# A gated delta-rule layer on one core: the loop body takes two neighbouring chunks at a time, in another order on every engine and with other PSUM banks

**Profiler page.** How to read it: one execution, slowest core, us unless ns; L and a number is a source line. 1 busy time by engine, 2 the same in 40 slices (tenths; PEclk the granted TensorE clock), 3 DMA queues, 4 the chain that set the end, 5 groups by cost and what they waited for, 6 DMA issues and landing times. The chain is left out here.

```text
span 3725.1 us, 195058 instructions
## 1 busy us (share of the span) xinstructions
PE 3292.6 (88%) x77978; PEld 2742.6 (74%) x77978; DVE 2605.8 (70%) x5465; ACT 2677.6 (72%) x5548; POOL 2301.4 (62%) x3558
## 2 busy tenths in 40 slices
PE   5699999999999999999999999999999999999775
PEld 4577777777777777777777777777777777777643
DVE  6677777777777777777777777777777777777453
ACT  2577777777777777777777777777777777777553
POOL 2456666666666666666666666666666666666345
PEclk9789999999999999999999999999999999999777
DMA  2223223232323232323323232323233232323111
GB/s 59 52 61 64 62 62 67 57 67 56 69 56 70 58 66 58 66 59 64 64 60 64 60 67 57 71 57 67 61 63 64 60 65 59 65 59 70 42 34 46
DMA packets 911057, 226.12 MB, mean 61 GB/s; under 512 B 820128, under 2 KB 894112, under 8 KB 911008
## 3 DMA queue, kind: packets, MB, share of 16 engines
q1 hardware_dynamic: 910848, 224.91, 28.8%
q0 software_dynamic: 160, 0.53, 0.0%
HBM read 169.73 MB, written 55.58 MB: 60 GB/s over the span
## 5 line engine op out<-in xcount | busy, mean ns | idle before, releaser
L852 DVE SCALAR_TENSOR_TENSOR cv<-ps,w_kq,cv 128x512 f32<-128x512 f32 x768 | 575.5, 749 | 417.1 <-ACT cv L719 403.5
L852 DVE SCALAR_TENSOR_TENSOR cv<-ps,w_v,cv 128x512 f32<-128x512 f32 x768 | 575.4, 749 | 153.0 <-ACT cv L719 134.9
L1016 POOL TENSOR_TENSOR accT<-accT,X 128x512 f32 (+1 forms) x128 | 163.3, 1276 | 530.2 <-ACT Y L817 530.2
L502 PE MATMUL ps<-xnT,w_kq 128*128 (+1 forms) x1024 | 325.7, 442 | 74.6 <-DVE cv L852 69.0
L502 PE MATMUL ps<-xnT,w_v 128*128 (+1 forms) x1024 | 335.2, 453 | 15.2 <-DVE cv L852 15.0
L1007 POOL TENSOR_TENSOR Sg<-S,tabR 128x512 f32<-128x512 f32 x256 | 333.8, 1323 | 0.0
L976 POOL TENSOR_TENSOR sc<-tabP,sc 128x8 f32<-128x8 f32 x128 | 26.3, 206 | 497.5 <-DVE sc L867 497.5
L765 ACT ACTIVATE Vt<-ps,sc 128x128 f32<-128x128 f32 x1024 | 278.8, 384 | 54.8 <-PE ps L571 54.8
L706 PE MATMUL ps<-wo_s,oo 128*128 128x128 f32 x2048 | 305.6, 309 | 1.2 <-issue 1.2
L967 POOL TENSOR_TENSOR Lm<-k_all,tabP 128x512 f32<-128x512 f32 x256 | 277.2, 1102 | 30.5 <-POOLq L182 30.5
L706 PEld LDWEIGHTS ps<-wo_s,oo 128*128 128x128 f32 x2048 | 280.8, 220 | 14.5 <-issue 1.7
(11 more groups left out here) (197 smaller groups left out, 8542.9 us busy)
## 6 DMA issues: line engine op xcount, KB each, us to landing
ex<-scrG SPq DMA_DIRECT2D x256, 128.0 KB, 2.9
scrN<-Nd SPq DMA_DIRECT2D x256, 128.0 KB, 2.6
Z<-scrZ SPq DMA_DIRECT2D x256, 128.0 KB, 3.2
X<-scrX SPq DMA_DIRECT2D x512, 64.0 KB
w_kq<-wtab SPq DMA_DIRECT2D x128, 132.0 KB, 2.2
w_v<-wtab SPq DMA_DIRECT2D x128, 132.0 KB, 2.5
wo_s<-wo SPq DMA_DIRECT2D x128, 128.0 KB, 2.8
NS<-scrN SPq DMA_DIRECT2D x128, 64.0 KB, 2.6
```

Of the source, the lines that this page charges most:

```text
L502: last = nc.tensor.matmul(pj[:, 4 * g:4 * g + 4, 0:CW], w[:, (j % 2) * P:(j % 2 + 1) * P], xnT3[:, 4 * g:4 * g + 4, bass.ds((n % NC) * C, ...
L852: nc.vector.scalar_tensor_tensor(cv4[:, j], pj[:, :, k:k + C], tap(j, k), cv4[:, j], ALU.mult, ALU.add).then_inc(conv[j].sem, 1)
```

**Old kernel.**

| what | value |
|---|---|
| time, median of 3 runs | 3735.81 us (3723.3 to 3737.05) |
| span of the profiled execution | 3725.1 us |
| its granted TensorE clock, mean | 0.922 |
| TensorE busy | 3292.6 us (88%), 77978 matmuls |
| VectorE busy | 2605.8 us (70%) |
| ScalarE busy | 2677.6 us (72%) |
| GpSimd busy | 2301.4 us (62%) |

**Task.**

```python
def _gdn_recurrence(q, k, v, alpha, beta):       # S: per batch and head, 64 x 128
    def step(S, inp):
        q_t, k_t, v_t, a_t, b_t = inp
        kS = einsum('bhd,bhdv->bhv', k_t, S)
        kkS = einsum('bhd,bhv->bhdv', k_t, kS)
        S = a_t * (S - b_t * kkS) + einsum('bhd,bhv->bhdv', k_t, v_t)
        o_t = einsum('bhdv,bhd->bhv', S, q_t)
        return (S, o_t)
...
# attention: q, k, v = causal_conv4_silu(x @ W.T); q, k L2-normalised;
#            o = recurrence(...); y = rms_norm(o) @ Wo.T
x = x + layernorm(attention(layernorm(x)))
x = x + layernorm(ffn(layernorm(x)))             # x is (8, 1024, 128), 16 heads, float32
```

**Modification.** Two neighbouring chunks, A and B, of one head pair make one pass, and the loop has 64 of them. Projections, convolutions, SiLU, squares, decay and the block inverse are done for both chunks at once, with 1024 columns where there were 512, or with 128 partitions where there were 64. What hangs on S is done for A and then for B. A projection is first copied raw from PSUM to SBUF, the three columns ahead of it being kept there from the pass before, and the taps read SBUF. The decay is no longer summed by matmuls but is exp(-|difference|) of cumulated sums, which are made ahead of the loop and brought by DMA. The scaling of the output by its RMS moves from ScalarE to VectorE, in one operation for each bank. The mean square and the two norms are made with 64 equal columns, of which one is read.

```diff
-CW = C + HALO
+PAIRS = STEPS // 2
+RAW = NB * (P + HALO)
...
+        raw = sb("raw", 4 * RAW)
+        cv = sb("cv", 2 * 1024)
+        sk, kB, sl_q = sb("sk", 1024), sb("kB", 512), sb("sl_q", 1024)
...
+        A, B = 0, 1
+        PB = {"Pk": 0, "Pq": 4, "Pv": 0, "Pw": 4, "nk": 4, "nq": 6, "gk": [4, 0], "gp": [4, 2], "ktr": [6, 4], "vt": [2, 4], "y0": [0, 2], "z0": [0, 6], "y1": [6, 6], "xt": [0, 4], "z1": [6, 0], "ks": [2, 2], "u": [2, 2], "ds": [2, 6], "o": [6, 6], "ms": [6, 4], "wo": [0, 2]}
...
+        def pe_proj(pe, p, j):
-                last = nc.tensor.matmul(pj[:, 4 * g:4 * g + 4, 0:CW], w[:, (j % 2) * P:(j % 2 + 1) * P],
-                                        xnT3[:, 4 * g:4 * g + 4, bass.ds((n % NC) * C, CW)], start=True, stop=True)
+                last = nc.tensor.matmul(bank(PB["P" + "kqvw"[j]] + g), w[:, (j % 2) * P:(j % 2 + 1) * P],
+                                        xnV[:, 4 * g:4 * g + 4, bass.ds((p % 8) * P, P)], start=True, stop=True)
...
-        def pe_dec(pe, n):
-            for i, o in enumerate((K_LE, K_GT)):
-                for cls in range(2):
-                    for a, z in HALF:
-                        c = (PB["dec"] + cls) * 512 + i * 4 * C
-                        last = nc.tensor.matmul(ps[place(cls, a), c:c + 4 * C], k_all[a:z, o + a:o + z],
-                                                Lm[a:z, i * 512 + cls * 4 * C:i * 512 + (cls + 1) * 4 * C], start=True, stop=True)
-            last.then_inc(dec_mm.sem, 1)
...
-        def pe_ms(pe, m):
-            for h in range(2):
-                for i in range(4):
-                    last = nc.tensor.matmul(ps[:, (PB["ms"] + h) * 512 + i:(PB["ms"] + h) * 512 + i + 1],
-                                            osq[:, h * 512 + i * P:h * 512 + (i + 1) * P], kc(K_ONE, 1), start=True, stop=True)
+        def pe_ms(pe, p, s):
+            for i in range(4):
+                for h in range(2):
+                    for e, (c, d) in enumerate(HALF):
+                        o = h * 512 + (2 * i + e) * C
+                        last = nc.tensor.matmul(ps[c:d, col64(PB["ms"][s], h, i)], osq[:, o:o + C], kc(K_ONE, C), start=True, stop=True)
+            last.then_inc(ms_mm[s].sem, 1)
...
-        def act_tap0(act, n, j):
-            nc.scalar.activation(cv4[:, j], pj[:, :, 0:C], ACT.Copy, scale=tap(j, 0)).then_inc(tap0[j].sem, 1)
+        def act_raw(act, p, j):
+            act.wait_ge(proj[j].sem, proj[j].at(p))
+            act.wait_ge(tail[j].sem, tail[j].at(p))
+            nc.scalar.activation(raw3[j][:, :, HALO:HALO + P], b3(bank(PB["P" + "kqvw"[j]], 2)), ACT.Copy).then_inc(raw_ok[j].sem, 1)
+        def act_tap0(act, p, j):
+            nc.scalar.activation(cv3[j], raw3[j][:, :, 0:P], ACT.Copy, scale=tap(j, 0)).then_inc(tap0[j].sem, 1)
...
-        def act_yr(act, m):
-                for i in range(4):
-                    last = nc.scalar.activation(yt[h][:, i * D:(i + 1) * D], ps[:, col128(PB["wo"], h, i)], ACT.Copy,
-                                                scale=ro[:, 4 * h + i:4 * h + i + 1])
...
-        def dve_conv(dve, n, j, lo=1, hi=TAPS):
-                nc.vector.scalar_tensor_tensor(cv4[:, j], pj[:, :, k:k + C], tap(j, k), cv4[:, j],
-                                               ALU.mult, ALU.add).then_inc(conv[j].sem, 1)
+        def dve_conv(dve, p, j, k):
+            nc.vector.scalar_tensor_tensor(cv3[j], raw3[j][:, :, k:k + P], tap(j, k), cv3[j],
+                                           ALU.mult, ALU.add).then_inc(conv[j].sem, 1)
...
+        def dve_yr(dve, p, s, h):
+            f = ro[:, 8 * s + 4 * h:8 * s + 4 * h + 4].rearrange("p (i o) -> p i o", o=1).to_broadcast([P, 4, D])
+            nc.vector.tensor_tensor(half(yt, h).rearrange("p (i d) -> p i d", i=4),
+                                    bank(PB["wo"][s] + h).rearrange("p (i d) -> p i d", i=4), f, ALU.mult).then_inc(yr_ok[h][s].sem, 1)
...
-        def pool_lm(pool, n):
+        def pool_diff(pool, p):
+            nc.gpsimd.tensor_tensor(E[:].rearrange("p (s b t) -> p s b t", s=2, b=NB), E[:].rearrange("p (s b t) -> p s b t", s=2, b=NB),
+                                    tabP4[:, bass.ds(p, 1), :, 0:8].rearrange("p o s b -> p (o s) b").rearrange(
+                                        "p s (b u) -> p s b u", u=1).to_broadcast([P, 2, NB, C]), ALU.subtract).then_inc(diff_ok.sem, 1)
+        def act_abs(act, p):
+            nc.scalar.activation(E[:], E[:], ACT.Abs).then_inc(abs_ok.sem, 1)
+        def act_exp(act, p):
+            nc.scalar.activation(E[:], E[:], ACT.Exp, scale=-1.0).then_inc(exp_ok.sem, 1)
...
         def program(eng, body):
-            body(eng, None, None, 0)
-            body(eng, None, 0, 1)
-            body(eng, 0, 1, 2)
-            with eng.Fori(1, STEPS - 3) as i:
-                body(eng, i, i + 1, i + 2)
...
+            for i in range(6):
+                body(eng, *at(i))
+            with eng.Fori(2, PAIRS - 4) as j:
+                body(eng, j + 4, j + 3, j + 2, j + 1, j)
+            for i in range(PAIRS, PAIRS + 4):
+                body(eng, *at(i))
```

More of the change, by code:

```diff
@@ L75, in at, with __init__ @@
         return step * self.per + (self.per if k is None else k)
+class Turn:
+    def __init__(self, sem, turn):
+        self.sem, self.turn = sem, turn
+    def at(self, pair):
+        return pair * 2 + self.turn + 1
 AX = mybir.AxisListType.X
@@ L171, in build @@
         cexp = sig("cexp")
-        xt = [KBuf for KBuf in (BD["KB"], BD["QG"])]
-        xn = [BD["PT"], BD["NM"]]
+        xt = [KT, QG]
+        xn = [PT, Nd]
         wab_s = cv[:, 0:64]
-        la = Vt
-        be = Rr
+        la = R
+        be = osq
         tmp = [U, S]
@@ L408, in build @@
[L408 to L424, removed]
@@ L437, in build @@
[L437 to L445, removed]
@@ new lines, in build @@
+        tabP4 = tabP[:].rearrange("p (q s k) -> p q s k", s=2, k=24)
+        tabR4 = tabR[:].rearrange("p (q s k) -> p q s k", s=2, k=16)
+        tails = k_all[:, K_TM:K_TM + PAIRS]
+        acc4 = accT[:].rearrange("p (c s k) -> p c s k", s=2, k=512)
+        xnV = xnT3[:, :, HALO:HALO + T]
+        raw3 = [raw[:, j * RAW:(j + 1) * RAW].rearrange("p (b t) -> p b t", b=NB) for j in range(4)]
+        cv3 = [cv[:, j % 2 * 1024:(j % 2 + 1) * 1024].rearrange("p (b t) -> p b t", b=NB) for j in range(4)]
@@ L452, in tap, with first @@
             return (w_kq, w_v)[j // 2][:, o:o + 1]
-        def first(n):
-            return isinstance(n, int) and n == 0
+        def first(p):
+            return isinstance(p, int) and p == 0
         def other(a):
@@ L782, in act_z1 @@
-        def act_z1(act, m):
-            act.wait_ge(z_mm.sem, z_mm.at(m))
-            zp = pair(PB["z1"]).rearrange("p g (b c) -> p g b c", b=4)
-            zs = two(half(BD["Z"], 0)).rearrange("p g (b c) -> p g b c", b=4)
+            for i in range(4):
+                for h in range(2):
+                    for e, (c, d) in enumerate(HALF):
+                        o = h * 512 + (2 * i + e) * C
+                        last = nc.tensor.matmul(ps[c:d, col64(PB["ms"][s], h, i)], osq[:, o:o + C], kc(K_ONE, C), start=True, stop=True)
@@ new lines, in act_ln, with act_ln_out @@
+        def act_ln(act, p):
+            act.wait_ge(n2_ok.sem, n2_ok.at(p))
+            if not first(p):
+                act.wait_ge(ro_in[B].sem, ro_in[B].at(p - 1))
+            act_ln_out(act, p)
+            nc.scalar.activation(sc[:, 32:64], sc[:, 0:32], ACT.Ln).then_inc(ln_ok.sem, 1)
+        def act_ln_out(act, p):
+            if not first(p):
+                for g in range(2):
+                    act.wait_ge(v_ok[g][B].sem, v_ok[g][B].at(p - 1))
+                if not (isinstance(p, int) and p == 1):
+                    for h in range(2):
+                        act.wait_ge(yr_ok[h][B].sem, yr_ok[h][B].at(p - 2))
@@ new lines, in act_v @@
+        def act_v(act, p, s, h):
+            act.wait_ge(v_tr[h][s].sem, v_tr[h][s].at(p))
+            act.wait_ge(rt_ok.sem, rt_ok.at(p))
+            if s == B:
+                act.wait_ge(u_mm[h][A].sem, u_mm[h][A].at(p))
+            elif not first(p):
+                act.wait_ge(u_mm[h][B].sem, u_mm[h][B].at(p - 1))
+            for i in range(4):
+                b = 4 * h + i
+                last = nc.scalar.activation(unit(R, b), ps[:, col128(PB["vt"][s], h, i)], ACT.Copy, scale=rv[:, 8 * s + b:8 * s + b + 1])
+            last.then_inc(v_ok[h][s].sem, 1)
@@ L934, in dve_z0, with act_u @@
-        def dve_z0(dve, m):
-            dve.wait_ge(z_mm.sem, z_mm.at(m, 1))
-            zp = pair(PB["z0"]).rearrange("p g (b c) -> p g b c", b=4)
-            zs = two(half(BD["Z"], 0)).rearrange("p g (b c) -> p g b c", b=4)
+            last.then_inc(z_ok[1][s].sem, 1)
+        def act_u(act, p, s, g):
+            act.wait_ge(u_mm[g][s].sem, u_mm[g][s].at(p))
+            if s == B:
+                act.wait_ge(o_mm[A].sem, o_mm[A].at(p))
+                act.wait_ge(ds_mm[A].sem, ds_mm[A].at(p))
+            elif not first(p):
```

(285 more changed lines are left out.)

1525 lines of the change are left out of this document (805 added, 720 removed).

**Outcome.** Run time went up by 2.2%.

The changed kernel takes 3812.13 us (median of 4 runs, 3803.95 to 3825.41) where the kernel before took 3736.43: a ratio of 1.0222, 95% interval 1.0194 to 1.0249. It is slower by 2.2%, and the time lies outside the predicted range.

A forecast was written before the change was run, and what follows sets the result against it. TensorE was taken to set the pace: 47.8 us a pair against 53 saves some 333 us over 64 pairs, pipeline filling gives back 25, so 3736 - 333 + 25 is about 3428; predicted 3430 us, 8 in 10 between 3260 and 3640.

The forecast's parts named there:

- TensorE's work was to fall: Loop over chunk pairs: TensorE's 48.6 us for two steps was to become some 44 us a pair.
- mean-square matmuls: On TensorE, 3.8 us a pair: split into twice as many of half the width, worth an estimated 1.3 us.
- decay matmuls: On TensorE: dropped by the new body, sparing 10.8 us per ten steps, 2.2 us a pair.
- TensorE was to keep its 92% of busy time: In the loop: TensorE's 44 us with the old share of hand-overs would make a pair 47.8 us, against 53.
- Twelve convolution operations from SBUF: On VectorE: 24 operations of 749 ns (18.0 us) become 12 of 1024 columns at 1226 ns, 14.7 us.
- VectorE was to end near 37 us a pair, ScalarE near 40: Loop work of both engines per pair, below TensorE's 44 us, so TensorE still leads.
- the terms named: VectorE per pair: convolutions 18.0 to 14.7 us, block inverse over 3 us less, output scaling some 2.8 more.
- Filling a pipeline of larger stages: Outside the steady loop: larger stages take longer to fill, giving back about 25 of some 333 us saved.
- The way to slower named in the prediction: In-order engines wait in turn with less slack; a 55 us pair gives about 3890 us; slower by over 0.5%: 0.13.
- convolutions that slow beside GpSimd: Part of the way to slower: VectorE convolutions reading SBUF slow beside GpSimd; no size of its own.

**Why the prediction was wrong.**

The main cause: the body of two chunks makes TensorE's code of a pass too long to stay in, so it is loaded anew in every pass, and TensorE, with nothing to wait for, stands for it. The kernel before has no packet of code between 207 and 3455 us; the changed one loads 11 of 16 KB a pass, stands 3.8 us at the head of the body and 4.5 us in the middle of calls, and most of these stands end 1.3 to 1.8 us after a packet has come in. That is 8.3 of the 54.5 us that a pass takes; some 0.5 of it, at the head, is there even when the code stays in. With the kernel before left as it is and TensorE's loop made two steps long, the same loading appeared and the time rose from 3729 to 4508 us. With the changed kernel's TensorE code shortened until it stayed in (four products of 64 columns made one of 256, which changes part of the products), the time fell to 3339 us, and with the same shortened calls written out pass behind pass instead of in a loop, so that they had to be loaded, it was 3535 us.

How long the code of a turn may be the runs only bound. With about 1200 records of matmuls and weight loads in a turn of TensorE's loop (the kernel before) or 1470 (shortened) the queue was quiet, with no packet over 207 to 3455 us and 429 to 3082 us; with 2400 (the kernel before, two steps in a turn) or 2430 (changed kernel) it was not, with 12 and 11 packets a turn. Written out, without the branch, the changed kernel lost the stand at the head and 121 us with it. What is loaded in between was not hidden either: the shortened calls loaded 5.9 packets more a pass when written out and took 3.4 us longer.

Point by point:

- TensorE's work was to fall from 48.6 to some 44 us a pair. Right: it measured 43.3 us a pass. Its mean-square matmuls took 132.8 / 55 = 2.4 us a pass instead of 3.8, and the decay matmuls were gone.
- TensorE was to keep its 92% of busy time, so that a pair takes 47.8 us. This step failed. The 92% came from a loop that loaded no code; the new body was busy 79% of the time and took 54.5 us. The stands, 8.3 us of idle time that the prediction put at nothing, are more than the 6.7 us between the two lengths: without them 43.3 us would be 94% of a pass. The prediction read durations and waits but never asked how many instructions the body holds.
- Twelve convolution operations from SBUF were put at 1226 ns, 14.7 us, by one operation on two SBUF tiles ahead of the loop. Mis-sized: they took 1435 and 1667 ns, 18.6 us a pass, and the trace shows where the rest came from: 1281 ns with no GpSimd instruction beside them, 1943 beside the GpSimd operation that keeps the three columns ahead. It mattered little to the time: with 4 of the 12 left out, some 400 us of VectorE's work, the kernel took 3787 us, 25 less.
- VectorE was to end near 37 us a pair, ScalarE near 40. Close: 37.7 and 37.2 us (54.5 x 183.33 / 265 and 54.5 x 181.06 / 265). For VectorE that is partly luck: the terms named add up to 35 (38.6 - 18.0 + 14.7 - 3 + 2.8), and the dearer convolutions, 3.9 us more, brought it up. In a pass of 54.5 us both engines were idle for some 17, so neither was full.
- Filling a pipeline of larger stages was to give back about 25 us. It did not show: a pass takes 54.5 us and two steps took 52.6, which over 64 passes is some 120 us, and the time rose by 76, so what lies outside the steady loop took less than before. Why was not tested.
- The way to slower named in the prediction was engines waiting for each other with a pass of 55 us. The length was nearly met, but by luck, as the mechanism was another. Its part on convolutions that slow beside GpSimd came true (1943 ns against 1281), without setting the pace. The wait of y for the inverse from DRAM, 2.6 us a pass, is real, but 2.0 us of it stayed (108.6 us in 54 passes) when the shortened code took a pass to 46.3 us, so it was not what made the kernel slower.

What the change would bring with its own matmuls and no loading was not run. An estimate: the shortened kernel's 3339 us and all of the 275 us by which TensorE's work differs (4.3 us in each of 64 passes) make 3614 us, still less than 3736. By that estimate, which is not shown by a run, the merged body saves time by itself, and the loading took it back, and more.

Not settled: how the loss divides between the branch and the loading in between. Writing TensorE's passes out gave 121 us back and took the head's stand away, but calls then stood longer (304 instead of 248 us in 55 passes). A branch hint at the head of TensorE's loop changed nothing (3810 against 3812 us), and why was not tried.

**What to carry to other kernels.**

Before two loop bodies are merged, count each engine's instructions in the merged body and look at the instruction queue in the DMA part of the page. Here the loops with a quiet queue (1200 and 1470 records of TensorE in a turn, 33 and 51 packets in the whole kernel) had no stands in calls to speak of (none, and 0.05 us a pass), and the TensorE programs that loaded (2400 and 2430 records in a turn, or written out; 394 to 770 packets) stood where no semaphore is, 2.8 to 5.5 us a pass or turn. Wider and fewer matmuls (with part of the products changed) kept the queue quiet and ran at 3339 us, where the full calls took 3812. "issue" idle time inside a call that has no wait (4.5 us a pass in the changed kernel, none in the kernel before) is the sign to look for.

**What the hardware showed that was not expected.**

- Loading code cost more than the stands that one sees. In the kernel before with two steps in one turn of TensorE's loop a turn cost 12.6 us more; the stands at the head (5.16 us in the turn shown) and in calls (204 us in 3600 us, 3.7 a turn) are part of it. The mean granted clock fell too, from 0.922 to 0.858.
- In the changed kernel eight in ten of TensorE's stands ended 1.28 to 1.75 us after a packet of code had come in.
- The clock was down behind the stand of 3.61 us at the head: in the stretch from 1046 to 1054.5 us (busy time by engine, then the clock, in the row below) it averaged 0.62, where the clock records of the trace hold 1.0 and 0.5 alone, and the key and query projections that run there took 796 ns a record over the loop, the value ones 634.

```profile
1046.00:1054.50 8.50, 8.12 (x58) 4.38 (x60) 5.97 (x11) 1.88 (x2) 5.26 (x7) 0.62 0.01 2
```

- A VectorE convolution on 1024 columns from SBUF slowed beside some operations of GpSimd. Over 400 to 3000 us of the changed kernel it took 1281 ns (median of 260; 1232 to 1287) with no GpSimd instruction beside it, and 1943 ns (127; 1552 to 2184) beside the GpSimd operation on 24 columns that keeps the three ahead; the longest, beside a GpSimd product from SBUF (L1042), took 3389. Not every one slowed it: the 27 that ran beside the sum into accT (L1088) and the end of Sg (L1075) took 1305. In the kernel before, on 512 columns from PSUM, it took 733 to 754 ns throughout. The two rows of the changed kernel over the whole span (ns min/median/max):

```profile
L872 DVE SCALAR_TENSOR_TENSOR cv<-raw,w_kq,cv x384: 1232/1284/3389, 110.7 to 3534.1; 128x1024 f32<-128x1024 f32 x192
L872 DVE SCALAR_TENSOR_TENSOR cv<-raw,w_v,cv x384: 1267/1522/2969, 126.0 to 3553.6; 128x1024 f32<-128x1024 f32 x192
```
